# The first batch's conditional L0 weights by halves of the input features, with GpSimd weighting two of each half's eight groups

## What was changed

The loads of the eight groups go by halves of the input features: groups 0 to 3 and 4 to 7 of the first half, then the mask and the L1 base, then groups 0 to 3, 4 to 6 and 7 of the second half. The two L0 and L1 biases get a small load of their own from ScalarE's queue. In each half VectorE weights and adds groups 0, 1, 4 and 6, GpSimd weights groups 2 and 3 and adds them in a buffer of its own, VectorE adds that sum, and TensorE mixes groups 5 and 7. The orders of TensorE, VectorE and ScalarE around it change to match, and in the application of the effective weight (all batches) the product with the low part of the weight comes ahead of the one with the low part of the input.

```diff
-W0_LOADS = ((0, 2), (2, 4), (4, 6), (6, 8))
-DVE_GROUPS, PE_GROUPS = (0, 1, 2, 4, 6), (3, 5, 7)
-LEAD_STEPS = len(DVE_GROUPS) + 1
+W0_LOADS = ((0, 0, 4), (0, 4, 8), (1, 0, 4), (1, 4, 7), (1, 7, 8))
+DVE_GROUPS, POOL_GROUPS, PE_GROUPS = (0, 1, 4, 6), (2, 3), (5, 7)
+LEAD_STEPS = KD * (len(DVE_GROUPS) + 1)
...
-        w0_raw = sb("w0_raw", [P, G, KD, D])
+        w0_raw = sb("w0_raw", [P, KD, G, D])
...
-        def mix_group(g, m):
-
+        def w0_load_of(m, g):
+
+            for i, (half, g0, g1) in enumerate(W0_LOADS):
+                if half == m and g0 <= g < g1:
+                    return i
+
+        def mix_group(pe, g, m):
+
+            pe.wait_ge(w0_loaded[w0_load_of(m, g)], 16)
             for k in range(KD):
-                nc.tensor.matmul(mix_cols(m, k), w0_raw[:, g, m, k * P:(k + 1) * P],
+                nc.tensor.matmul(mix_cols(m, k), w0_raw[:, m, g, k * P:(k + 1) * P],
                                  scaled[:, PE_GROUPS.index(g), :], start=g == PE_GROUPS[0] and k == 0, stop=False,
                                  skip_group_check=True)
 
         def mix_rest(pe, m):
 
-            pe.wait_ge(w0_step, len(DVE_GROUPS) + m)
+            pe.wait_ge(w0_step, (len(DVE_GROUPS) + 1) * (m + 1))
...
-                return nc.tensor.matmul(aux_ps[m][:, :], weff_h[:, k, cols(m)], xf_l[:, 0, k, :], start=False,
+                nc.tensor.matmul(aux_ps[m][:, :], weff_h[:, k, cols(m)], xf_l[:, 0, k, :], start=False, stop=False)
+            def low_high(m, k):
+                return nc.tensor.matmul(aux_ps[m][:, :], weff_l[:, k, cols(m)], xf_h[:, 0, k, :], start=False,
                                         stop=k == KD - 1)
-            def low_high(m, k):
-                nc.tensor.matmul(aux_ps[m][:, :], weff_l[:, k, cols(m)], xf_h[:, 0, k, :], start=False, stop=False)
             pe.wait_ge(weff_high, KD * b + 1)
             pe.wait_ge(x_high, x_no(b, 0, 0) + 1)
             high_high(0, 0)
             high_high(1, 0)
+            pe.wait_ge(weff_split, KD * b + 1)
+            low_high(0, 0)
             pe.wait_ge(x_split, x_no(b, 0, 0) + 1)
             high_low(0, 0)
-            high_low(1, 0)
-            pe.wait_ge(weff_split, KD * b + 1)
-            low_high(0, 0)
             pe.wait_ge(weff_high, KD * b + KD)
             pe.wait_ge(x_high, x_no(b, 0, 1) + 1)
             high_high(0, 1)
+            pe.wait_ge(x_split, x_no(b, 0, 1) + 1)
+            high_low(0, 1)
+            low_high(1, 0)
             pe.wait_ge(weff_split, KD * b + KD)
-            low_high(0, 1)
-            pe.wait_ge(x_split, x_no(b, 0, 1) + 1)
-            high_low(0, 1).then_inc(app_done, 1)
-            low_high(1, 0)
+            low_high(0, 1).then_inc(app_done, 1)
+            high_low(1, 0)
             high_high(1, 1)
-            low_high(1, 1)
-            high_low(1, 1).then_inc(app_done, 1)
+            high_low(1, 1)
+            low_high(1, 1).then_inc(app_done, 1)
...
+        def pool_part(i):
+            return w0_blocks[:, i, :]
...
-        def w0_lead(dve, groups):
+        def w0_lead(dve, m, groups):
 
             for g in groups:
-                for i, (g0, _) in enumerate(W0_LOADS):
-                    if g == g0:
-                        dve.wait_ge(w0_loaded[i], 16)
+                dve.wait_ge(w0_loaded[w0_load_of(m, g)], 16)
                 if g > 0:
-                    dve.wait_ge(w0_step, DVE_GROUPS.index(g))
-                if g != DVE_GROUPS[-1]:
-                    add_group(g, slice(0, KD)).then_inc(w0_step, 1)
-                else:
-                    for m in range(KD):
-                        add_group(g, slice(m, m + 1)).then_inc(w0_step, 1)
+                    dve.wait_ge(w0_step, m * (len(DVE_GROUPS) + 1) + DVE_GROUPS.index(g))
+                add_group(g, slice(m, m + 1)).then_inc(w0_step, 1)
+
+        def add_pool_sum(dve, m):
+
+            dve.wait_ge(pool_step, 3 * (m + 1))
+            dve.wait_ge(w0_step, m * (len(DVE_GROUPS) + 1) + len(DVE_GROUPS))
+            nc.vector.tensor_tensor(w0_sum[:, m, :], w0_sum[:, m, :], pool_part(0), ALU.add).then_inc(w0_step, 1)
+
+        def pool_groups(pool, m):
+
+            if m > 0:
+                pool.wait_ge(w0_step, m * (len(DVE_GROUPS) + 1))
+            for i, g in enumerate(POOL_GROUPS):
+                pool.wait_ge(w0_loaded[w0_load_of(m, g)], 16)
+                nc.gpsimd.tensor_scalar(pool_part(i), w0_raw[:, m, g, :], cur[:, g:g + 1], None, ALU.mult)\
+                    .then_inc(pool_step, 1)
+            pool.wait_ge(pool_step, 3 * m + 2)
+            nc.gpsimd.tensor_tensor(pool_part(0), pool_part(0), pool_part(1), ALU.add).then_inc(pool_step, 1)
...
-                g0, g1 = W0_LOADS[i]
-                sp.dma_start(w0_raw[:, g0:g1, :], w0[:, g0:g1, :]).then_inc(w0_loaded[i], 16)
+                m, g0, g1 = W0_LOADS[i]
+                sp.dma_start(w0_raw[:, m, g0:g1, :], w0[:, g0:g1, m, :]).then_inc(w0_loaded[i], 16)
 
             sp.dma_start(tab_sb[:, :, :], tab).then_inc(tab_loaded, 16)
             load_w0(0)
             load_w0(1)
-            sp.dma_start(const_sb[:, C_MASK:C_W], consts[:, LORA + C_MASK:LORA + C_W]).then_inc(mask_loaded, 16)
+            sp.dma_start(const_sb[:, C_MASK:C_BIAS0], consts[:, LORA + C_MASK:LORA + C_BIAS0]).then_inc(mask_loaded, 16)
+            sp.dma_start(const_sb[:, C_W:], consts[:, LORA + C_W:]).then_inc(base_loaded, 16)
             load_w0(2)
-            sp.dma_start(const_sb[:, C_W:], consts[:, LORA + C_W:]).then_inc(base_loaded, 16)
             load_w0(3)
+            load_w0(4)
...
-            pe.wait_ge(w0_loaded[1], 16)
-            for m in range(KD):
-                mix_group(3, m)
             pe.wait_ge(a_t_stored, 1)
+            b0_lora_products(pe, act_ps[1])
+            mix_group(pe, 5, 0)
             turn_mask(pe, MASK_PS)
-            b0_lora_products(pe, act_ps[1])
-            pe.wait_ge(w0_loaded[2], 16)
-            for m in range(KD):
-                mix_group(5, m)
+            mix_group(pe, 7, 0)
+            mix_rest(pe, 0)
             bias_lora_products(pe, act_ps[1])
-            bias_base_products(pe, act_ps[1])
-            pe.wait_ge(w0_loaded[3], 16)
-            for m in range(KD):
-                mix_group(7, m)
-                mix_rest(pe, m)
             pe.wait_ge(w1_ready, 1)
-            for m in range(KD):
-                merged_products(pe, m, PROD_PS[m], w1_f)
+            merged_products(pe, 0, PROD_PS[0], w1_f)
+            for g in PE_GROUPS:
+                mix_group(pe, g, 1)
+            bias_base_products(pe, act_ps[1], 0)
+            mix_rest(pe, 1)
+            bias_base_products(pe, act_ps[1], 1)
+            merged_products(pe, 1, PROD_PS[1], w1_f)
...
+            pool.wait_ge(cur_copied, 1)
+            for m in range(KD):
+                pool_groups(pool, m)
...
+            act.dma_start(const_sb[:, C_BIAS0:C_W], consts[:, LORA + C_BIAS0:LORA + C_W]).then_inc(bias_loaded, 16)
...
+            act.wait_ge(mask_turned, 1)
+            nc.scalar.activation(mask_t, MASK_PS[:, :], ACT.Copy).then_inc(mask_t_stored, 1)
             act.wait_ge(tables_warm, 1)
             nc.scalar.activation(table_probe[:, :], ranked[:, 0, 0:1], ACT.Silu).then_inc(tables_warm, 1)
-            act.wait_ge(mask_turned, 1)
-            nc.scalar.activation(mask_t, MASK_PS[:, :], ACT.Copy).then_inc(mask_t_stored, 1)
             act.wait_ge(first_x, 16)
             round_x(act, 0)
+            high_weff(act, 0, 0)
             act.wait_ge(x_moved, 16)
             round_x(act, 1)
-            for k in range(KD):
-                high_weff(act, 0, k)
+            high_weff(act, 0, 1)
...
-            w0_lead(dve, (0, 1, 2))
-            w0_lead(dve, (4,))
+            w0_lead(dve, 0, DVE_GROUPS)
+            add_pool_sum(dve, 0)
             dve.wait_ge(cond_doubled, 1)
             dve.wait_ge(b0_lora_done, 1)
             nc.vector.tensor_tensor(from_b0[:, :], act_ps[1][:, 0:B], cond2[:, :], ALU.mult).then_inc(from_b0_done, 1)
             first_w1(dve)
-            w0_lead(dve, (6,))
             mask_first(dve, 0)
-            input_low(dve, 0, 0)
-            mask_first(dve, 1)
+            w0_lead(dve, 1, DVE_GROUPS)
+            add_pool_sum(dve, 1)
             dve.wait_ge(w1_ready, 1)
             add_weff(dve, 0, 0, PROD_PS[0], w1_f)
+            mask_first(dve, 1)
+            low_weff(dve, 0, 0)
+            input_low(dve, 0, 0)
+            add_weff(dve, 0, 1, PROD_PS[1], w1_f)
             input_low(dve, 0, 1)
-            add_weff(dve, 0, 1, PROD_PS[1], w1_f)
-            low_weff(dve, 0, 0)
             low_weff(dve, 0, 1)
```

More of the change, by code:

```diff
@@ L159, in build @@
         tab_loaded, lora_loaded = sem("tab_loaded"), sem("lora_loaded")
-        mask_loaded, base_loaded = sem("mask_loaded"), sem("base_loaded")
+        mask_loaded, base_loaded, bias_loaded = sem("mask_loaded"), sem("base_loaded"), sem("bias_loaded")
         w0_loaded = [sem(f"w0_loaded{i}") for i in range(len(W0_LOADS))]
@@ L178, in build @@
```

(37 more changed lines are left out.)

## What the kernel has to compute

```python
masked_w = weight * mask[None]                         # L0: 8 groups of 256x256
w_bot = einsum('bg,got->bot', cond_8, masked_w)
x = x + einsum('bnt,bot->bno', x, w_bot) + bias
x = x + x @ W_base.T + b_base + 2 * lora(x, cond_8)    # L1, As and Bs of rank 16
up, gate = x @ W_up[e].T + b_up[e], x @ W_gate[e].T + b_gate[e]   # L2, e = argmax(cond_8)
x = x + (silu(up) * gate) @ W_down[e].T + b_down[e]    # hidden 512
x = x + sum(w[i] * mlp(x, gate[i], up[i], down[i]) for i in top2) + mlp(x, *shared)   # L3, hidden 1024
```

## Baseline

| what | before |
|---|---|
| time, median of 3 | 495.86 us (494.91 to 496.93) |
| the profiled execution's own time | 496.46 us |
| its span | 494.7 us |
| TensorE busy | 489.3 us, 99% of the span |
| VectorE busy | 360.0 us, 73% |
| ScalarE busy | 176.5 us, 36% |
| GpSimd busy | 2.2 us, 8 instructions |
| granted TensorE clock | 1.00 |

### One profiled run, no edit

The page is one execution under the profiler, slowest core; times in us unless marked ns, Lnnn a source line. Parts: engine busy times, 40 slices in busy tenths (PEclk is TensorE's granted clock), DMA queues, the critical chain, the costliest instruction groups (busy, mean ns, idle before and its releaser), DMA issues.

```text
span 494.7 us, 6573 instructions
## 1 busy us (share of the span) xinstructions
PE 489.3 (99%) x2202; PEld 404.4 (82%) x2202; DVE 360.0 (73%) x584; ACT 176.5 (36%) x272; POOL 2.2 (0%) x8
## 2 busy tenths in 40 slices
PE   7999999999999999999999999999999999999997
PEld 6788888888888888888888888888888888888886
DVE  4887999668776879775868678867676764666664
ACT  5646233335342333323543323332534122333330
POOL 0010000000000000000000000000000000000000
PEclk9999999999999999999999999999999999999999
DMA  8823421511313102322323110252122200130001
GB/s 291 352 93 116 125 71 55 194 71 64 129 64 106 43 0 69 96 112 70 121 76 115 42 42 16 64 167 93 64 97 94 90 18 1 64 123 6 0 1 43
DMA packets 17010, 42.74 MB, mean 86 GB/s; under 512 B 8672, under 2 KB 8928, under 8 KB 16992
## 3 DMA queue, kind: packets, MB, share of 16 engines
q1 hardware_dynamic: 15120, 38.58, 22.7%
q10 hardware_dynamic: 1872, 3.93, 2.3%
HBM read 39.62 MB, written 2.10 MB: 84 GB/s over the span
## 4 chain that ended last, share of the span: by engine, by line
PE 97%; DMA 1%; DVE 0%; SPq 0%; issue 0%; DVEq 0%
PE act_ps L220 10%; PE act_ps L222 10%; PE lin_ps L220 10%; PE lin_ps L222 10%; PE act_ps L221 10%; PE lin_ps L221 10%; PE out_ps L222 9%; PE out_ps L220 9%; PE out_ps L221 9%; PE aux_ps L222 2%; PE aux_ps L220 2%; PE aux_ps L221 2%; DMA w_raw<-w_dram 1%; PE aux_ps L423 1%; PE aux_ps L428 1%; PE aux_ps L425 1%
## 5 line engine op out<-in xcount | busy, mean ns | idle before, releaser
L499 ACT ACTIVATE act_out<-act_ps 128x512 f32<-128x512 f32 x96 | 57.4, 598 | 246.3 <-PE act_ps L222 238.9
L559 DVE SCALAR_TENSOR_TENSOR hid_f<-act_out,cur_mix,lin_ps 128x512 f32<-128x512 f32 x64 | 47.7, 746 | 67.9 <-PE lin_ps L222 67.9
L572 DVE TENSOR_TENSOR hid_l<-hid_f,hid_h 128x512 fp32r<-128x512 f32 x112 | 77.5, 692 | 3.9
L474 DVE TENSOR_TENSOR ring_l<-raw,ring_h 128x768 fp32r<-128x768 f32 x80 | 76.1, 951 | 0.1
L468 ACT ACTIVATE ring_h<-raw 128x768 fp32r<-128x768 f32 x80 | 66.8, 838 | 0.0
L570 DVE CAST hid_h<-hid_f 128x512 fp32r<-128x512 f32 x112 | 47.9, 427 | 5.0 <-DVE hid_f L556 0.7
L220 PE MATMUL act_ps<-x_h,ring_h 128*128 128x512 f32 x128 | 49.9, 390 | 0.0
L221 PE MATMUL act_ps<-x_h,ring_l 128*128 128x512 f32 x128 | 49.8, 389 | 0.0
L222 PE MATMUL act_ps<-x_l,ring_h 128*128 128x512 f32 x128 | 49.8, 389 | 0.0
L220 PE MATMUL lin_ps<-x_h,ring_h 128*128 128x512 f32 x128 | 49.8, 389 | 0.0
L221 PE MATMUL lin_ps<-x_h,ring_l 128*128 128x512 f32 x128 | 49.8, 389 | 0.0
(11 more groups left out here) (191 smaller groups left out, 822.2 us busy)
## 6 DMA issues: line engine op xcount, KB each, us to landing
raw<-w_dram SPq DMA_DIRECT2D x44, 768.0 KB, 4.3
w_raw<-w_dram SPq DMA_DIRECT2D x4, 512.0 KB, 7.2
out_dram<-out_sb ACTq DMA_DIRECT2D x7, 256.0 KB, 2.0
x_f<-x_dram ACTq DMA_DIRECT2D x3, 512.0 KB, 4.0
w_t<-w_blocks SPq DMA_DIRECT2D x48, 16.0 KB, 1.8
x_f<-x_dram SPq DMA_DIRECT2D x2, 256.0 KB, 9.2
const_sb<-consts_dram SPq DMA_DIRECT2D x1, 258.0 KB, 6.8
out_sb<-consts_dram ACTq DMA_DIRECT2D x1, 256.0 KB, 3.0
```

Source lines behind the costliest of these rows:

```text
L474: eng.tensor_tensor(l, src, h.bitcast(F32), ALU.subtract).then_inc(weight_split, 1)
L499: nc.scalar.activation(act_out[:, par, :], act_ps[par][:, :], ACT.Gelu_apprx_tanh).then_inc(act_done, 1)
L559: ins = nc.vector.scalar_tensor_tensor(out=hid_f[:, par, :], in0=act_out[:, par, :], scalar=cur_mix[:, e:e + 1], in1=lin_ps[par][:, :], op ...
L572: nc.vector.tensor_tensor(hid_l[:, buf, :], hid_f[:, par, :], hid_h[:, buf, :].bitcast(F32), ALU.subtract).then_inc(hid_split, 1)
```

## On the chip

Change in run time: +0.22%.

| what | before | after |
|---|---|---|
| time, median of 8 runs each | 495.89 us (494.91 to 496.93) | 497.06 us (496.59 to 498.10) |
| ratio after/before | | 1.0022, 95% interval 1.0012 to 1.0032 |
| the profiled execution | 496.46 us, span 494.7 | 498.10 us, span 496.2 |
| GpSimd busy | 2.2 us | 7.9 us |
| granted TensorE clock over the span | 1.000 | 0.997 in the profiled run and 1.000 in the other seven |

The kernel became about 1 us slower, 0.2%. In a second set of runs the changed kernel took 497.12 us (10 runs) and the kernel before 496.51 us (31 runs), a ratio of 1.0015 (1.0006 to 1.0025). The two intervals overlap. What differs between the sets is the kernel before (495.89 and 496.51 us), not the changed one; why the first set shows twice the difference of the second is left open.

A forecast was written before the change was run, and what follows sets the result against it. TensorE, full once layer 2's stream starts, was taken as the bound, so only an earlier start gains. Half 1's steps put the apply at 15.8 instead of 16.6 us, 0.6 to 0.8 us off: likeliest 495.3 us, range 493.9 to 496.9.

The forecast's parts named there:

- Where the time is set: Layer 2's TensorE stream, from 19.64 us: TensorE stays full after it, so only an earlier start gains, one for one.
- the price of GpSimd's work: Second half, before layer 2: 1.3 us for GpSimd's add, 0.5 for each of two multiplies, 2.3 in all, done at 13.3.
- two steps on TensorE: After GpSimd's sum of the second half: mixing the rest at about 0.45 us and the merged product at 1.0.
- The gain of the halves: Before layer 2: only half 1 stands behind the last load; TensorE starts applying at 15.8 instead of 16.6 us.
- The rival: GpSimd's multiplies cost 1.4 us each like its adds, half 1's sum comes at 15.2, kernel ends at 496.9; no own chance.

## Afterwards

### Why the prediction was wrong

The prediction said 495.3 us, 0.15% faster, in a range of 493.9 to 496.9 us. The measured 497.06 us are 1.2 us above the 495.89 us of before; in a second set of runs the difference was 0.6 us. It was wrong in the direction, and 0.2 us outside its range.

**The main cause.** GpSimd's weighted sum of the second half of the input features comes last. In the changed kernel VectorE has its own four groups together and then stands idle for 0.96 us, at full clock as well, until GpSimd is done; TensorE begins the long stream of products at 20.19 us where the kernel before begins at 19.64. With the two groups given to TensorE instead, it begins at 19.70 us and the kernel takes 496.55 us, against 496.51 before and 497.12 with GpSimd; with them given to VectorE it takes 496.61 us at full clock. With GpSimd's work kept and only its sum not awaited it takes 496.75 us. The span, the time from the first to the last instruction, was 495.1 us in the median with GpSimd awaited, 0.4 above the kernel before's; the three kernels without that wait had 494.55 to 494.8. On another chip two kernels that still await GpSimd's sum (the bias load put back with the mask, the last two weight loads joined) had spans within 0.1 us of the kernel before's, so the 0.4 us are shown on one chip only. Two further parts: the small load of the biases on ScalarE's queue costs 0.2 us outside the span (time less span 1.96 us with it, 1.75 without it and before), and in some runs TensorE's clock fell.

**Where the time is set: right.** The prediction said that nothing but the start of the stream counts, as TensorE is full after it. From the start of the stream to the end the spans are 475.1 us before and 475.1 us (495.3 - 20.19) after.

**The step that failed: the price of GpSimd's work.** It was put at 2.3 us for the second half: 1.3 for the add of 256 columns, scaled from an add of 128 columns at 0.73 us, and 0.5 for each of two multiplies, from a select of 128 columns at 0.29 us. The run at full clock shows 2.20 us for the two multiplies and 0.72 us for the add, from 11.26 to 14.26 us: 3.0 us. The two guesses were off in opposite directions. The select was no measure for a multiply, which takes 0.92 to 1.16 us. The add was put too high, as the 0.73 us were the mean of two adds that differ much. The kernel before has them one by one, with VectorE's instruction beside the first:

```profile
34.36 0.95 DVE L474 TENSOR_TENSOR shared_l<-raw,shared_h 128x768 fp32r<-128x768 f32 x1
...
34.60 1.03 POOL L932 TENSOR_TENSOR const_sb<-const_sb,ident 128x128 f32<-128x128 f32 x1 [33.24 <-DVE hid_l L572]
...
35.60 0.46 POOL L932 TENSOR_TENSOR const_sb<-const_sb,ident 128x128 f32<-128x128 f32 x1
```

The add of 128 columns took 1.03 us beside VectorE and 0.46 us after it; the add of 256 columns took 0.72 us with VectorE idle. So the time does grow with the width, but half of the number that was doubled came from an add beside VectorE's instruction. No run tests that VectorE made that add longer; idleness before it is a poor explanation, as the first multiply after 4.6 us of idle time took 0.995 us and the next one 0.92. With GpSimd starting at 11.26 us and not at 11.0, the sum was ready at 14.3 us and not 13.3. The Trainium skill (GPSIMD Engine Reference, section 4.1) puts GpSimd at about twice VectorE's time for two inputs and roughly at line rate for one. For two inputs the trace is near it, 0.72 against 0.42 us for the add; for one it differs, about 1 us against VectorE's 0.35 us for the multiply by a scalar, and the measurement decides.

**Behind the sum, two steps on TensorE were too small.** From the sum to the end of the merged product the prediction had 0.45 for each of three steps (VectorE's add, the product by which TensorE takes that sum into the mix, the mask), 1.0 for the merged product and 0.2 for hand-overs: 2.55 us. The trace has 0.43, 0.71, 0.42 and 1.13 us with the waits between them: from 14.26 to 17.13, 2.87 us. The waits are 0.2 us as predicted; the mix took 0.71 for 0.45 us and the merged product 1.13 for 1.0. Together (0.3 for GpSimd's later start, 0.7 for its work, 0.3 here) they are the 1.3 us by which TensorE starts to apply the effective weight at 17.14 us and not at 15.8.

**The gain of the halves was eaten.** The prediction counted on only half 1 (the second half of the input features) standing behind the last load. That is so, but in half 1 nothing overlaps: the mix of the rest, the mask and the merged product follow one after the other. In the kernel before, TensorE mixed one half while VectorE masked the other, and had no gap between 12.73 and 16.60 us. Its chain of waits:

```profile
12.73 0.55 PE aux_ps L379 x4
13.28 0.45 PE aux_ps L387 x4
13.73 0.45 PE aux_ps L379 x4
14.18 0.45 PE aux_ps L387 x4
14.62 1.98 PE lin_ps L403 x8
16.60 0.64 PE aux_ps L423 x2
```

Behind VectorE's last step (13.08 us) it took 3.5 us to the apply. In the changed kernel at full clock it takes 2.4 us behind VectorE's add (14.73 to 17.14), so the halves do shorten this part by 1.1 us. But that add ends 1.65 us later than VectorE's last step did before: 0.26 because its own four groups are together only at 13.34 us, 0.96 of waiting for GpSimd, 0.43 for the add itself. The difference of the two, about 0.55 us, is how much later the stream starts. With TensorE taking GpSimd's groups by halves, it is 3.5 us again: from 13.10 to 16.64. By the trace TensorE's own mixing holds the first 1.35 of these, and the mask and merged product of half 1 alone stand after it. So the halves without GpSimd only equal the kernel before.

**The cost of the load: not thought of.** The change gives the biases of the first two layers a small load of their own from ScalarE's queue, and the prediction named it nowhere. It costs 0.2 us outside the span: with that load put back into the mask's, time less span fell from 1.96 to 1.75 us.

**The rival was nearer.** The way to the other side that the prediction named, GpSimd's multiplies as dear as its add, gave 496.9 us (by its own steps 15.2 + 2.55 = 17.75 us for the apply, it would be 497.0). The mechanism was the one that came, with multiplies of 1.1 us and the sum at 14.3 us where it had 1.4 and 15.2. That its time is so near the measured 497.06 us is in part luck: the traces and the bias load make 0.6 to 0.7 us, and the rest of the first set's 1.2 us is the kernel before, which took 495.89 us there and 496.51 in the second set.

### What to carry to other kernels

Before giving GpSimd a share of work that another engine waits for, find the time of just that operation at just that width: another operation is no measure (here an add of 256 columns took 0.72 us, a multiply by a scalar of that width about 1 us, a select of 128 columns 0.3 us). Take single instructions and not the mean of a pair, and look at what VectorE does beside them (an add of 128 columns took 0.46 us alone and 1.03 us beside VectorE). A chain cut into halves gains only if the last half's own steps don't end later by as much as the part behind them gets shorter; count the steps of the last half one by one, on every engine. When effects are under 1 us, compare the time with the span and look at the clock of each single run, as a median can be pulled by either.

### What the runs showed of the hardware that was not expected

- GpSimd and VectorE slow each other: VectorE's add of two tiles in SBUF, with GpSimd's sum not awaited, took 0.83 us beside GpSimd's add and 0.42 us alone; GpSimd's add took 0.92 and 0.72 us. In the kernel before a GpSimd add of 128 columns took 1.03 us beside a VectorE instruction with two inputs and 0.46 us after it. The Trainium skill (SBUF — State Buffer, sections "Who interferes with whom" and "SBUF: two separate sides") says that a VectorE instruction with two SBUF inputs contends with a GpSimd instruction that reads SBUF, and that one of them blocks for the whole instruction; the traces agree on the contention. Of the two adds side by side both were longer, which doesn't show which one was held.
- One more small load on ScalarE's queue at the head of the kernel cost 0.20 us outside the span (1.96 against 1.75 us), while one load less on SyncE's queue changed nothing (1.95 us).
- The clock of TensorE fell for some microseconds in some runs: in 2 of 18 of the changed kernel (the mean over the span 0.997, each about 1 us longer), in 5 of 10 with VectorE taking the groups (0.997, 1.4 us longer), in 3 of 12 with the bias load back (0.993, 2.4 us longer), in 1 of 12 with the last two loads joined (0.997, 1.5 us longer), in none of 10 with TensorE taking them and in none of 10 with GpSimd's sum not awaited, and in 1 of 56 of the kernel before (0.990, 501.62 us). From 13 to 16 us TensorE was busy for 1.84 of 3 us in the profiled run in which it fell, for 2.83 us where TensorE took the groups and for 3.00 in the kernel before. But it was busy for only 1.80 us in a run of the changed kernel in which the clock held, so the idle time there doesn't decide it alone. Why it fell in one run and not in another stays open.
